# Adjacency masks made two tiles at a time, from five double staging buffers, with six whole chunks in the first layer of a four-layer graph attention kernel

**Profile.** One profiled execution on the slowest core, in us unless ns is written; L12 is line 12 of the kernel. 1 busy time (PEld: TensorE's weight loads), 2 busy tenths in 40 slices (PEclk: granted clock), 3 DMA queues, 4 the chain that ended last, 5 costly groups with the idle time before them and its releaser, 6 DMA issues.

```text
span 710.2 us, 20499 instructions
## 1 busy us (share of the span) xinstructions
PE 594.7 (84%) x8864; PEld 564.7 (80%) x8864; DVE 588.6 (83%) x1158; ACT 597.2 (84%) x700; POOL 52.8 (7%) x22
## 2 busy tenths in 40 slices
PE   5579879799897889989796898989796898989890
PEld 4579778689886879889696897979696897989880
DVE  4899999999879778797879779797879779898863
ACT  3878976878897999798798999897798999898950
POOL 0000030030100102010000102010000101020100
PEclk9699999999999999999999999999999999999996
DMA  9999999988320010101001010101001010100000
GB/s 300 389 408 408 408 390 410 406 306 291 120 62 1 2 33 2 32 2 32 2 2 32 2 31 2 32 3 32 1 2 32 1 32 2 47 2 18 1 17 17
DMA packets 40973, 76.51 MB, mean 108 GB/s; under 512 B 23088, under 2 KB 23088, under 8 KB 40880
## 3 DMA queue, kind: packets, MB, share of 16 engines
q1 hardware_dynamic: 40560, 75.13, 29.3%
q10 hardware_dynamic: 320, 0.05, 0.0%
HBM read 74.07 MB, written 1.09 MB: 106 GB/s over the span
## 4 chain that ended last, share of the span: by engine, by line
DVE 32%; PE 29%; ACT 20%; issue 10%; DMA 3%; POOL 3%; SPq 1%; another core or an unknown queue 0%; POOLq 0%; DVEq 0%; ACTq 0%
PE ps L1041 24%; ACT steps L1134 17%; DVE mask L1297 7%; DVE edges L1466 6%; DVE edges L1477 6%; DVE sums L621 3%; DMA mask<-in_adjT_dram 3%; POOL small L681 3%; PE ps L1055 2%; PE ps L1088 2%; DVE small L658 1%; DVE sums L655 1%; DVE steps L1434 1%; DVE sums L637 1%; DVE sums L631 1%
## 5 line engine op out<-in xcount | busy, mean ns | idle before, releaser
L1041 PE MATMUL ps<-vals,edges 128*128 128x130 f16 x8192 | 532.4, 223 | 73.1 <-DVE edges L1466 32.4
L1041 PEld LDWEIGHTS ps<-vals,edges 128*128 128x128 fp8e4 x8192 | 502.5, 98 | 94.6 <-DVE edges L1466 28.6
L1134 ACT ACTIVATE steps<-srow,cols 128x1024 fp8e4<-128x1024 f32 x488 | 520.7, 1140 | 22.1 <-DVE edges L1477 20.9
L1466 DVE SCALAR_TENSOR_TENSOR edges<-steps,mask 128x512 uint32<-128x512 uint32 x256 | 175.6, 686 | 36.7 <-PE ps L1041 30.2
L1477 DVE TENSOR_TENSOR edges<-steps,mask 128x512 uint32<-128x512 uint32 x240 | 164.6, 686 | 13.6 <-PE ps L1041 12.6
L681 POOL TENSOR_TENSOR small<-small,halfneg 128x8 f32<-128x8 f32 x16 | 52.1, 3258 | 647.5 <-DVE small L674 647.5
L1297 DVE TENSOR_SCALAR mask<-mask 128x1024 uint8<-128x1024 int32 x82 | 55.3, 686 | 2.5 <-DMA mask<-in_adjT_dram 2.3
L621 DVE SCALAR_TENSOR_TENSOR sums<-ps,cols,sums 128x130 f32<-128x130 f32 x128 | 36.8, 344 | 20.3 <-ACT sums L609 12.5
L609 ACT COPY sums<-ps 128x390 f32<-128x390 f32 (+1 forms) x48 | 18.6, 452 | 31.3 <-PE ps L1041 29.5
L1297 DVE TENSOR_SCALAR mask<-stage 128x1024 uint8<-128x1024 int32 x46 | 31.2, 687 | 4.6 <-issue 2.4
L1038 PE MATMUL ps<-vals,mask 128*128 128x130 f16 x256 | 32.7, 224 | 0.0
(11 more groups left out here) (84 smaller groups left out, 253.0 us busy)
## 6 DMA issues: line engine op xcount, KB each, us to landing
mask<-in_adjT_dram SPq DMA_DIRECT2D x82, 512.0 KB, 8.9
stage<-in_adjT_dram SPq DMA_DIRECT2D x46, 512.0 KB, 7.4
srow<-row_scratch SPq DMA_DIRECT2D x11, 512.0 KB
x<-in_x_dram SPq DMA_DIRECT2D x4, 256.0 KB, 4.5
out_dram<-x SPq DMA_DIRECT2D x8, 128.0 KB, 2.5
row_scratch<-proj SPq DMA_DIRECT2D x11, 4.0 KB
wall<-in_W_dram SPq DMA_DIRECT2D x4, 16.0 KB, 8.2
srow<-in_a_dram SPq DMA_DIRECT2D x3, 0.5 KB, 6.6
```

The costliest lines, as they stand in the source:

```text
L1041: last = nc.tensor.matmul(sums, lhs, vals[:, t, part::2, :], start=t == 0 and b % 3 == 0, stop=t == NB - 1, skip_group_check=True)
L1134: last = nc.scalar.activation(m.steps[:, c % TRING, u, :], m.srow[:, g % 2, :], ACT.Relu, scale=-K, bias=d_column(g, last_layer)[:, t:t + ...
L1466: nc.vector.scalar_tensor_tensor(edges32[:, slot(g, c, 0, first)], steps32[:, tslot], EDGE_WORD, mask, ALU.bitwise_xor, ALU.bitwise_and).t ...
```

**Old kernel.**

| What | Value |
|---|---|
| Profiled execution | 712.1 us, span 710.2 us |
| TensorE busy | 594.7 us (84%) |
| VectorE busy | 588.6 us (83%) |
| ScalarE busy | 597.2 us (84%) |
| Masks (L1297), 82 and 46 of them | 55.3 and 31.2 us |
| Positive edges (L1466) x256 | 175.6 us |
| Negative edges (L1477) x240 | 164.6 us |
| Products of edges (L1041) x8192 | 532.4 us |
| Products of the mask (L1038) x256 | 32.7 us |
| HBM read | 74.07 MB |

**Task.**

```python
Wh = h @ W
e = leaky_relu((Wh @ a1)[:, None] + (Wh @ a2)[None, :])
scores = where(adj > 0, e, -big)
h = layernorm(h + elu(softmax(scores, axis=1) @ Wh))
```

**Patch.** A mask instruction now takes two tiles (2048 int32 per partition), so 64 replace 128. The staging area and the last 28 tiles of the mask are one piece of memory, cut into five buffers of two tiles; the first four are used until the masks of their place come due. A load brings two tiles (1 MB). The counts ahead are halved with the size, so the same number of tiles is asked for by the same turn, save that four and then six tiles instead of five and then seven are masked at two early places. In the first layer six of the sixteen chunks of a window are whole, not four.

```diff
-WHOLE = {True: (2, 5, 8, 11), False: ()}
+WHOLE = {True: (1, 3, 5, 7, 9, 11), False: ()}
...
-LENT = 7
+PAIR_SLOTS = 5
 LENT_FIRST = 4
-LOADS_FIRST = 8
-EARLY_MASKS = (4, 5, 7)
-AHEAD_FIRST, AHEAD_MOST, MOST_AT, MASKED_AT = 10, 26, 44, 61
+LOADS_FIRST = 4
+EARLY_MASKS = (2, 2, 3)
+AHEAD_FIRST, AHEAD_MOST, MOST_AT, MASKED_AT = 5, 13, 44, 61
...
+def lent_until(slot):
+
+    return LENT_FIRST + 2 * LENT_FIRST * slot if slot < PAIR_SLOTS - 1 else NB
+
+
 def adjacency_slots():
 
 
-    last_use, slots = [-1] * (SRING + LENT), []
-    for n in range(WG * NB):
-        t = n - (WG - 1) * NB
-        open_slots = [s for s in range(SRING + LENT) if s < SRING or LENT_FIRST * (s - SRING + 1) > t]
+    last_use, slots = [-1] * PAIR_SLOTS, []
+    for n in range(WG * NC):
+        t = CT * (n - (WG - 1) * NC)
+        open_slots = [s for s in range(PAIR_SLOTS) if lent_until(s) > t]
...
-    m.mask = sb("mask", [P, WG, NB, 2, GN], FP8)
+    m.mask_and_stage = sb("mask", [P, WG * NB * WN + SRING * WN * 4], U8)
+    m.mask = m.mask_and_stage[:, 0:WG * NB * WN].bitcast(FP8).rearrange("p (w t h n) -> p w t h n", w=WG, t=NB, h=2)
     m.x = sb("x", [P, NB, D], F32)
-    m.stage = sb("stage", [P, SRING, CT, GN], I32)
+    m.stage = m.mask_and_stage[:, WG * NB * WN:].bitcast(I32).rearrange("p (a h n) -> p a h n", a=SRING, h=CT)
...
-        lent = m.mask[:].bitcast(I32)[:, WG - 1, LENT_FIRST:LENT_FIRST * (LENT + 1), :, :].rearrange(
-            "p (s t) h n -> p s (t h n)", s=LENT)
+        lent = m.mask_and_stage[:, ((WG - 1) * NB + LENT_FIRST) * WN:].bitcast(I32).rearrange(
+            "p (s n) -> p s n", s=PAIR_SLOTS)
...
-            most = MOST_AT * CT + AHEAD_MOST
+            most = MOST_AT + AHEAD_MOST
             if turn <= MOST_AT:
                 return AHEAD_FIRST + (most - AHEAD_FIRST) * turn // MOST_AT
-            return min(WG * NB, most + (WG * NB - most) * (turn - MOST_AT) // (MASKED_AT - MOST_AT))
+            return min(WG * NC, most + (WG * NC - most) * (turn - MOST_AT) // (MASKED_AT - MOST_AT))
...
-            adj_v = adjT.rearrange("(t p) (g i) -> g t p i", p=P, g=WG)
+            adj_v = adjT.rearrange("(c u p) (g i) -> g c p u i", p=P, u=CT, g=WG)
...
-                sp.dma_start(stage_of(n), adj_v[n // NB, n % NB]).then_inc(adj_loaded[slot], 16)
+                sp.dma_start(stage_of(n).rearrange("p (u i) -> p u i", u=CT), adj_v[n // NC, n % NC]
+                             ).then_inc(adj_loaded[slot], 16)
...
-                nc.vector.tensor_scalar(mask8[:, g, t, :, :].rearrange("p h n -> p (h n)"), stage_of(n),
+                nc.vector.tensor_scalar(mask8[:, g, c * CT:(c + 1) * CT, :, :].rearrange("p t h n -> p (t h n)"), stage_of(n),
                                         0, EDGE_BYTE, ALU.is_gt, ALU.mult).then_inc(masked, 1)
```

More of the change, by code:

```diff
@@ L203, in general @@
         prob = region(5, 2).rearrange("p (r i) -> p r i", r=2)
-        stage = m.stage[:].bitcast(F32).rearrange("p a t n -> p (a t) n")
+        stage = m.stage.bitcast(F32).rearrange("p a t n -> p (a t) n")
         diag = stage[:, 0:2, :]
@@ L212, in general @@
         mu, q, top, r1, r2, q2 = (cols[:, 4 * NB + GB * k:4 * NB + GB * (k + 1)] for k in range(6))
-        mask8 = m.mask[:].bitcast(U8)
+        mask8 = m.mask.bitcast(U8)
         slope = m.pcur[:, 0:1]
@@ L698, in fast @@
         w_loaded = sem("w_loaded")
-        adj_loaded = [sem(f"adj_loaded{n}") for n in range(SRING + LENT)]
+        adj_loaded = [sem(f"adj_loaded{n}") for n in range(PAIR_SLOTS)]
         zeroed = sem("zeroed")
@@ L758, in fast @@
         edges32 = m.edges[:].bitcast(U32)
-        mask32 = m.mask[:].bitcast(U32).rearrange("p g t h n -> p g t (h n)")
-        mask8 = m.mask[:].bitcast(U8)
+        mask32 = m.mask.bitcast(U32).rearrange("p g t h n -> p g t (h n)")
+        mask8 = m.mask.bitcast(U8)
         vals = m.vals[:].rearrange("p (t k n) -> p t k n", t=NB, k=4)
@@ L773, in fast @@
         row_dram = nc.dram_tensor("row_scratch", (2, WN), F32, kind="Internal").ap()
-        lent = m.mask[:].bitcast(I32)[:, WG - 1, LENT_FIRST:LENT_FIRST * (LENT + 1), :, :].rearrange(
-            "p (s t) h n -> p s (t h n)", s=LENT)
+        lent = m.mask_and_stage[:, ((WG - 1) * NB + LENT_FIRST) * WN:].bitcast(I32).rearrange(
+            "p (s n) -> p s n", s=PAIR_SLOTS)
         block = ctx.enter_context(nc.Block())
         def stage_of(n):
-            slot = adj_slots[n][0]
-            return m.stage[:, slot, :, :].rearrange("p h n -> p (h n)") if slot < SRING else lent[:, slot - SRING, :]
+            return lent[:, adj_slots[n][0], :]
         def loads_in_slot(n):
@@ L787, in masks_before @@
         def masks_before(turn):
-            most = MOST_AT * CT + AHEAD_MOST
+            most = MOST_AT + AHEAD_MOST
             if turn <= MOST_AT:
                 return AHEAD_FIRST + (most - AHEAD_FIRST) * turn // MOST_AT
-            return min(WG * NB, most + (WG * NB - most) * (turn - MOST_AT) // (MASKED_AT - MOST_AT))
+            return min(WG * NC, most + (WG * NC - most) * (turn - MOST_AT) // (MASKED_AT - MOST_AT))
         def values32(k, first):
-            flat = flat_sums if first else m.stage[:].bitcast(F32).rearrange("p a b n -> p (a b n)")
+            flat = flat_sums if first else m.stage.bitcast(F32).rearrange("p a b n -> p (a b n)")
             n = k % slots(first)
@@ L889, in _ @@
                 sp.dma_start(avec[:, l, :], avecs[l]).then_inc(w_loaded, 16)
-            for n in range(LOADS_FIRST, WG * NB):
+            for n in range(LOADS_FIRST, WG * NC):
                 load(n)
@@ L1290, in make_mask @@
             def make_mask(n):
-                g, t = n // NB, n % NB
+                g, c = n // NC, n % NC
                 dve.wait_ge(adj_loaded[adj_slots[n][0]], 16 * loads_in_slot(n))
-                if g == WG - 1 and t % LENT_FIRST == 0 and t >= LENT_FIRST:
-                    lender = SRING + t // LENT_FIRST - 1
-                    dve.wait_ge(masked, max(i + 1 for i in range(n) if adj_slots[i][0] == lender))
-                nc.vector.tensor_scalar(mask8[:, g, t, :, :].rearrange("p h n -> p (h n)"), stage_of(n),
+                for lender in range(PAIR_SLOTS):
+                    if g == WG - 1 and c * CT == lent_until(lender):
+                        dve.wait_ge(masked, max(i + 1 for i in range(n) if adj_slots[i][0] == lender))
+                nc.vector.tensor_scalar(mask8[:, g, c * CT:(c + 1) * CT, :, :].rearrange("p t h n -> p (t h n)"), stage_of(n),
                                         0, EDGE_BYTE, ALU.is_gt, ALU.mult).then_inc(masked, 1)
@@ L1586, in layer @@
                             if first and c == VALUES_AT:
-                                dve.wait_ge(masked, WG * NB)
+                                dve.wait_ge(masked, WG * NC)
                             if c in (VALUES_AT, VALUES_AT + 1):
```

**Predicted.** The prediction took VectorE and adjacency transfers to bound the first layer, TensorE its last window. With 4 us less and 2 us more, 2 to 3 us faster in all, it expected 706.3 us, 701.0 to 711.0 holding it 8 times in 10.

**Outcome.** The edit cost 0.82% of the run time.

The kernel got slower: 713.93 us (median of 19 runs, 709.58 to 719.78) against 708.56 us before (19 runs, 705.46 to 712.54), ratio 1.0082 with a 95% interval of 1.0061 to 1.0103. The forecast was 706.3 us.

The account below looks back on a forecast made before the run.

Parts of the forecast that it names:

- VectorE's saving: First layer: 64 pairs each save 0.08 us (5.1 us) and eight negative edges drop (5.5 us), together 10.6 us.
- That only some 4 us of it would count, as transfers set the pace up to turn 44: First layer: VectorE is some 4 us behind transfers at 406 GB/s; it gains 4 us, the rest becomes waiting.
- 127.67 and 173.63 us as the starts of the second and third windows: First layer: times read from the chain as when the second and third windows of rows began.
- 4 less and 2.1 more: Sum over the kernel: 4 us less, 2 us more, given as 2 to 3 us faster in all.
- Two more whole chunks cost TensorE 2.1 us in the last window: First layer: each whole chunk adds 16 products, 1.03 us; hidden in three windows, costing 2.1 us in the last.
- the last window holds no wait for transfers: First layer, 180 to 200 us: TensorE busy 19.28 us, transfers at 133 GB/s, so the last window is TensorE's.
- The strongest way to the other side: Fourth window: three or fewer buffers left, transfers starve from 140 us, VectorE waits, 713 us; slower by over 0.5% 0.17.

**Why the prediction was wrong.**

The main cause of the slowdown is the last load of the adjacency. The double buffers leave one buffer at the end of the first layer, and loads pass through it one after the other. The last is issued 2.4 us before VectorE is ready for it, where it was 6.3 us before the change, and its mask starts 8.5 us after the issue, where it was 8.7 us. So VectorE waits 6.05 us for it instead of 2.39, TensorE stands idle for 4.1 us and then restarts at half its clock. With that one load left out the kernel took 708.51 us, 1.0020 of the time before, where the whole change takes 1.0082; and the kernel before, with only its last tile made to share the buffer masked just ahead of it, took 1.0065.

- **VectorE's saving: near in size.** The forecast was 0.08 us per pair and eight negative edges fewer. A pair takes 1223 ns against 2 x 686 for two singles, but two singles follow each other at 0.605 us; pairs with work right behind them show 1.14 us in the chain, so 0.07 us is saved per pair. The Trainium skill ("VectorE: DVE Perf Modes", the section on the TRN2 errata) gives a measured fixed term of about 150 cycles in the duration of a single instruction, and this trace agrees: 2 x 686 - 1223 is 149 ns, or 143 cycles at the 0.96 GHz given there.
- **That only some 4 us of it would count, as transfers set the pace up to turn 44: near in size, 2.6 us in these traces.** That is how far ahead the new kernel's third window of rows ended. The gain came with the whole chunks: with single tiles and six whole chunks that window ended 3.1 us ahead (168.84 against 171.89 us), with pairs and four whole chunks 0.1 us behind (171.99). VectorE's waits for transfers ahead of the fourth window were 5.2 us after the change and 1.5 us before it, which fits a saving that became waiting. The prediction also took 127.67 and 173.63 us as the starts of the second and third windows; ScalarE's copies put the ends of the second and third there (124.12 and 171.89 us). No term of the sum rests on it. And 4 less and 2.1 more are 1.9 us, where the forecast took 2.7 us off.
- **Two more whole chunks cost TensorE 2.1 us in the last window, because it bounds that window: not what was seen.** With six whole chunks and single tiles the fourth window took 41.9 us, 0.6 us less than before, of which up to 1 us can be the shorter wait for its last tile. A TensorE busy for 19.28 of 20 us was read as a limit on the products; in that run it made 305 products from 180 to 200 us, hardly more than 300, while ScalarE was busy for 19.99 of the 20. The two were full together, so busy TensorE did not prove that products were the price; which of them set the pace was not tested.
- **The step that failed: the last window holds no wait for transfers, so nothing is lost there but TensorE's 2.1 us.** Low traffic (133 GB/s from 180 to 200 us) was taken as transfers that no longer matter. It was traffic that waited for buffers: ahead of the last four loads the queue of the kernel before waited 13.8 us in all for masks to be made. After the change the fourth window took 46.5 us instead of 42.5, and 42.1 with the last load left out and the two more whole chunks still in.
- **The strongest way to the other side, buffers scarce in the fourth window, at 713 us: this is what happened (713.93 us), but it was held to be unlikely.** Its transfers were to starve from 140 us on; the price was paid at the last load. The 713 us were not added up from terms, so that they came within 1 us is luck. The buffers left for the last two loads could be counted from the diff: one.

Two things stay open. With the last load left out the first layer ended 3.0 us ahead of the kernel before in the traces (211.47 against 214.43 us), yet its median is 0.9 us behind; for the whole change the traces show 1.4 us behind at that point, and the medians 5.4. So some 4 us are lost that the first layer of these traces doesn't show, and no run says where. The later layers of single traces are no guide: with the same code there they took 495.8 us in the kernel before and 490.3 us in that with only the last tile's buffer shared. Single tiles with six whole chunks have less of it (first layer 3.7 us ahead, median 2.1 us ahead, ratio 0.9974). And why the pairs with four whole chunks took 1.0200 is only partly seen.

**What to carry to other kernels.**

Where staging buffers lie in memory that is given back, count for the last loads how many buffers each still finds and which work must free them: a bandwidth averaged over the stage doesn't show a loop of load, use and load. A low rate of transfers near the end of a stage may be a queue that waits for a buffer, so look at the consumer's last wait before calling the stage bound by something else. The Trainium skill says it in short ("DMA: Bandwidth & Descriptors", the rules for kernel authors): to overlap a transfer with work, "Issue the DMA early, do compute, wait on its semaphore late"; this case agrees: with 6.3 us of work between issue and wait the wait was 2.39 us, with 2.4 us of work it was 6.05 us.

**What the runs showed of the hardware.**

- A transfer of 4 KB in pieces of 4 bytes, issued 0.4 us behind a load of 1 MB on the same queue, delayed that load's completion: 8.46 us from issue to mask with it, 5.3 us without it, and 5.02 us for the load of 1 MB before it, which had nothing right behind it. The bytes had stopped moving by 204 us, 2.8 us before the mask began. The Trainium skill ("DMA: Bandwidth & Descriptors", queues, rings and completion order) has the completion's increment land only after every earlier write of the same DMA engine. That rule alone would not let pieces issued later hold it up; the measurement decides, and how they do it was not shown.
- The size of the last load did not set its time: with those pieces behind it, 512 KB took 8.7 us from issue to mask in the kernel before and 8.1 us when issued later still, 1 MB took 8.5 us.
- An idle TensorE paid twice: after 4.1 us without products the granted clock was 0.50 from 209 to 212 us, with 12 or 13 products in a row of 1 us instead of 21 or 22. With the last load left out the clock was 1.00 over 200 to 220 us, and 258 products ran there instead of 217.
